# A three-layer graph attention kernel: double-buffered loads, a split float32r projection in layer A, no copies by DMA, and new orders of work

### What does this kernel compute?

```python
# A
Wh = x @ W
e = leaky_relu(e_i[:, :, None] + e_j[:, None, :], 0.2)
attention = softmax(where(adj == 0, -1e9, e), axis=2)
x1 = layernorm(x + elu(attention @ Wh))
# B, C: gat_layer(x, mask, W, a_src, a_dst, bias), mask = (adj > 0) | eye
xl = (x @ W).reshape(B, N, H, F)
attn = softmax(where(mask, leaky_relu(asrc + adst, 0.2), -1e9), axis=1)
out = einsum('bsdh,bshf->bdhf', attn, xl) + bias
# whole
h = elu(gat_layer(x1, mask, W1, ...))          # B
out = layernorm(x1 + gat_layer(h, mask, W2, ...))  # C
```

### Which lines change?

- The loads of x transposed, x, adj and adj transposed get two buffers each, with a semaphore for each buffer; all four are issued for the batch that enters, and wait for the readers of the batch two earlier.
- The mask of B and C (`gate_bc`) and x1 + b2 (`x1b`) get three buffers each that both layers read; the two copies by DMA are gone.
- The projection of layer A is done as in B and C: ScalarE makes the high part (`high_a`), GpSimd the low part (`low_a`), and TensorE three float32r products for each pair of 128-row blocks.
- The orders of the steps on all engines, and the PSUM banks they use, are new; the last batch leaves in iteration NB + 5 and not NB + 4. The bank's release is tracked by a list (`take_bank`) and not by a table.

```diff
-            for i in range(NB + 4):
+            for i in range(NB + 5):
...
             def load_xT(t):
                 if active(t):
-                    if t.later:
-                        for tile in range(NT):
-                            sp.wait_ge(A.s_lin[tile][0], t.last())
-                    sp.dma_start(xTin[:, :, :], xT_v[t.at]).then_inc(s_x, DMA)
+                    if t.at >= 2:
+                        sp.wait_ge(s_loA, t.this() - 2)
+                    sp.dma_start(xTin[t.at % 2][:, :, :], xT_v[t.at]).then_inc(s_x[t.at % 2], DMA)
...
-                x1_to_c(t3)
-                load_adjT(t1)
-                gate_to_c(t2)
-                store(t4)
+                store(t5)
...
+            def low_a(t):
+                if active(t):
+                    pool.wait_ge(s_hiA, t.this())
+                    if t.later:
+                        for tile in range(NT):
+                            pool.wait_ge(A.s_lin[tile][0], t.last())
+                    pool.tensor_tensor(A.inl[:, :, :], xTin[t.at % 2][:, :, :], A.inh[:, :, :].bitcast(F32), ALU.subtract)\
+                        .then_inc(s_loA, 1)
...
+            def high_a(t):
+                if active(t):
+                    act.wait_ge(s_x[t.at % 2], t.loaded())
+                    if t.later:
+                        act.wait_ge(s_loA, t.last())
+                        for tile in range(NT):
+                            act.wait_ge(A.s_lin[tile][0], t.last())
+                    nc.scalar.activation(A.inh[:, :, :], xTin[t.at % 2][:, :, :], ACT.Copy).then_inc(s_hiA, 1)
...
-            def gate_b(t):
-                if active(t):
-                    dve.wait_ge(s_adjT, t.this(DMA))
-                    if t.later:
-                        for s in B.s_max:
-                            dve.wait_ge(s, t.last())
-                        dve.wait_ge(s_g2c, t.last(DMA))
+            def make_gate_b(t):
+                if active(t):
+                    dve.wait_ge(s_adjT[t.at % 2], t.loaded())
+                    if t.at >= 3:
+                        for s in B.s_max + C.s_max:
+                            dve.wait_ge(s, t.this() - 3)
...
+            def take_bank(b, ended, t):
+
+                for s, count in held[b]:
+                    pe.wait_ge(s, count)
+                held[b] = [(s, t.this()) for s in ended]
...
-            def project_a(tile, b, t):
-                if active(t):
-                    bank_free(pe, b, A.s_v[tile][0], t)
-                    if t.first:
-                        pe.wait_ge(A.s_wab, 2 * A.KT)
-                    pe.wait_ge(s_x, t.this(DMA))
-                    for k in range(A.KT):
-                        last = nc.tensor.matmul(PS[b][:, 0:D + 2], xTin[:, k, tile * P:(tile + 1) * P], A.W[:, k, 0, :],
-                                                start=(k == 0), stop=(k == A.KT - 1))
-                    last.then_inc(A.s_lin[tile][0], 1)
-
             def project(L, tile, g, b, t):
...
-                    for s in [s_loB] if L is B else s_loC:
+                    for s in [s_loA] if L is A else [s_loB] if L is B else s_loC:
...
+                spread(B, 0, 4, t3)
+                weigh(A, 1, 1, t2)
+                transpose_weights(C, 0, 3, t5)
+                weigh(A, 0, 6, t2)
+                project(B, 1, 1, 7, t3)
+                project(B, 0, 1, 3, t3)
+                if t3.first:
+                    column_sums(3, B.s_v[0][1])
+                weigh(C, 0, 1, t5)
+                spread(B, 1, 0, t3)
+                weigh(C, 1, 3, t5)
+                project(C, 0, 0, 7, t4)
+                project(A, 0, 0, 6, t1)
+                project(A, 1, 0, 5, t1)
+                project(C, 1, 0, 4, t4)
+                transpose_weights(B, 0, 6, t3)
+                transpose_weights(B, 1, 7, t3)
+                spread(C, 0, 0, t4)
+                spread(A, 0, 5, t1)
+                weigh_head(0, 3, t3)
+                transpose_weights(B, 2, 7, t3)
+                transpose_x1(1, t2)
+                weigh_head(1, 3, t3)
+                weigh_head(2, 2, t3)
+                transpose_weights(B, 3, 7, t3)
+                project(B, 0, 0, 4, t2)
+                project(B, 1, 0, 0, t2)
+                transpose_weights(A, 0, 6, t1)
+                weigh_head(3, 2, t3)
```

More of the change, by code:

```diff
@@ L40, in this, with loaded @@
         return (self.at + 1) * step
+    def loaded(self):
+        return (self.at // 2 + 1) * DMA
     def last(self, step=1):
@@ L92, in gat_kernel @@
             L.W = sb("W" + L.name, [P, L.KT, L.H, L.F + 2])
-        for L in (B, C):
+        for L in LAYERS:
             L.Wh = sb("Wh" + L.name, [P, L.KT, L.H, L.F + 2], F32R)
             L.Wl = sb("Wl" + L.name, [P, L.KT, L.H, L.F + 2], F32R)
[L98 to L101, removed]
+        xTin = [sb(f"xTin{i}", [P, A.KT, N]) for i in range(2)]
+        xres = [sb(f"xres{i}", [P, NT, D]) for i in range(2)]
+        adj_in = [sb(f"adj_in{i}", [P, NT, N], I32) for i in range(2)]
+        adjT_in = [sb(f"adjT_in{i}", [P, NT, N], I32) for i in range(2)]
+        gate_a = sb("gate_a", [P, NT, N], BF16)
+        gate_bc = [sb(f"gate_bc{i}", [P, NT, N], BF16) for i in range(3)]
         for L in LAYERS:
             n = L.name
[L104 to L107, removed]
+            L.inh = sb("inh" + n, [P, L.KT, N], F32R)
+            L.inl = sb("inl" + n, [P, L.KT, N], F32R)
             L.V = sb("V" + n, [P, NT, L.H, L.F + (2 if L is B else 3)])
@@ L125, in gat_kernel @@
         x1 = sb("x1", [P, NT, D])
-        x1b = sb("x1b", [P, NT, D])
-        x1c = sb("x1c", [P, NT, D])
+        x1b = [sb(f"x1b{i}", [P, NT, D]) for i in range(3)]
         ehid = sb("ehid", [P, B.H, N])
@@ L140, in gat_kernel @@
                 sem(k + L.name) for k in ("weights_loaded_", "score_columns_", "weights_rounded_", "weights_split_"))
-        s_x, s_xr, s_adj, s_adjT = (sem(n) for n in ("xT_loaded", "x_loaded", "adj_loaded", "adjT_loaded"))
-        s_out, s_g2c, s_x2c = sem("out_stored"), sem("gate_to_c"), sem("x1_to_c")
+        s_x, s_xr, s_adj, s_adjT = (
+            [sem(f"{n}{i}") for i in range(2)] for n in ("xT_loaded", "x_loaded", "adj_loaded", "adjT_loaded"))
+        s_out = sem("out_stored")
         s_gA, s_gB, s_diag = sem("gateA_made"), sem("gateB_made"), sem("gateB_diagonal")
@@ L218, in load_xT @@
                 if active(t):
-                    if t.later:
-                        for tile in range(NT):
-                            sp.wait_ge(A.s_lin[tile][0], t.last())
-                    sp.dma_start(xTin[:, :, :], xT_v[t.at]).then_inc(s_x, DMA)
+                    if t.at >= 2:
+                        sp.wait_ge(s_loA, t.this() - 2)
+                    sp.dma_start(xTin[t.at % 2][:, :, :], xT_v[t.at]).then_inc(s_x[t.at % 2], DMA)
             def load_adj(t):
                 if active(t):
-                    if t.later:
-                        sp.wait_ge(s_gA, t.last())
-                    sp.dma_start(adj_in[:, :, :], adj_v[t.at]).then_inc(s_adj, DMA)
+                    if t.at >= 2:
+                        sp.wait_ge(s_gA, t.this() - 2)
+                    sp.dma_start(adj_in[t.at % 2][:, :, :], adj_v[t.at]).then_inc(s_adj[t.at % 2], DMA)
             def load_adjT(t):
                 if active(t):
-                    if t.later:
-                        sp.wait_ge(s_gB, t.last())
-                    sp.dma_start(adjT_in[:, :, :], adjT_v[t.at]).then_inc(s_adjT, DMA)
+                    if t.at >= 2:
+                        sp.wait_ge(s_gB, t.this() - 2)
+                    sp.dma_start(adjT_in[t.at % 2][:, :, :], adjT_v[t.at]).then_inc(s_adjT[t.at % 2], DMA)
             def load_residual(t):
                 if active(t):
[L238 to L242, removed]
-                if active(t):
[L244 to L249, removed]
-                if active(t):
[L251 to L255, removed]
+                    if t.at >= 2:
+                        sp.wait_ge(s_t0, t.this() - 2)
+                    sp.dma_start(xres[t.at % 2][:, :, :], x_v[t.at]).then_inc(s_xr[t.at % 2], DMA)
             def store(t):
@@ L262, in body @@
             def body(i):
-                t0, t1, t2, t3, t4 = i.batch(0), i.batch(1), i.batch(2), i.batch(3), i.batch(4)
+                t0, t1, t2, t3, t4, t5 = i.batch(0), i.batch(1), i.batch(2), i.batch(3), i.batch(4), i.batch(5)
                 load_adj(t0)
-                load_residual(t1)
+                load_adjT(t0)
+                load_residual(t0)
                 load_xT(t0)
-                x1_to_c(t3)
-                load_adjT(t1)
-                gate_to_c(t2)
-                store(t4)
+                store(t5)
             sp.dma_start(A.W[:, :, 0, 2:D + 2], w0.rearrange("(k p) f -> p k f", p=P)).then_inc(A.s_wld, DMA)
@@ L327, in residual @@
                     pool.wait_ge(s_y0, t.this())
-                    pool.wait_ge(s_xr, t.this(DMA))
-                    pool.tensor_tensor(y0[:, :, :], y0[:, :, :], xres[:, :, :], ALU.add).then_inc(s_t0, 1)
```

(208 more changed lines are left out.)

54 lines of the change are left out of this document (9 added, 45 removed).

### What did one profiled run look like?

The page is one execution under the profiler, slowest core; times in us unless marked ns, Lnnn a source line. Parts: engine busy times, 40 slices in busy tenths (PEclk is TensorE's granted clock), DMA queues, the critical chain, the costliest instruction groups (busy, mean ns, idle before and its releaser), DMA issues. The chain is left out here.

```text
span 720.7 us, 17574 instructions
## 1 busy us (share of the span) xinstructions
PE 650.2 (90%) x4104; PEld 569.4 (79%) x4104; DVE 603.4 (84%) x2368; ACT 484.5 (67%) x1219; POOL 450.3 (62%) x810
## 2 busy tenths in 40 slices
PE   2478999999999999999899999999999999999883
PEld 1367788888888888888788888888888888888772
DVE  3566789989988989988889999899999889888862
ACT  1245777776777777787677776777777777777551
POOL 0215666766667766766667666666677666666752
PEclk9588999999999999999999999999999999999996
DMA  7211112322232213222232223222222123222111
GB/s 216 68 38 59 53 40 95 97 89 67 96 97 95 71 64 97 96 89 67 96 96 81 68 82 96 88 69 96 96 96 89 62 79 94 71 88 67 53 37 44
DMA packets 56085, 58.41 MB, mean 81 GB/s; under 512 B 3760, under 2 KB 51504, under 8 KB 55984
## 3 DMA queue, kind: packets, MB, share of 16 engines
q1 hardware_dynamic: 53152, 55.06, 23.7%
q10 hardware_dynamic: 2832, 2.23, 1.0%
HBM read 36.31 MB, written 8.39 MB: 62 GB/s over the span
## 5 line engine op out<-in xcount | busy, mean ns | idle before, releaser
L346 POOL TENSOR_SCALAR probB<-probB,rdenB 128x256 f32<-128x256 f32 x256 | 119.2, 478 | 101.9 <-DVE rdenB L654 97.8
L428 ACT ACTIVATE probB<-probB,shiftB 128x256 f32<-128x256 f32 x256 | 127.4, 500 | 66.8 <-DVE probB L637 54.1
L873 PE MATMUL PS<-probTB,VB 128*128 128x256 f32 x512 | 126.9, 389 | 0.0
L637 DVE SCALAR_TENSOR_TENSOR probB<-PS,VB,gatedB 128x256 f32<-128x256 f32 x256 | 110.6, 474 | 0.3 <-issue 0.2
L873 PEld LDWEIGHTS PS<-probTB,VB 128*128 128x128 f32 x512 | 91.1, 193 | 17.3 <-ACT probTB L439 8.5
L357 POOL TENSOR_TENSOR inlC<-hidT,inhC 128x512 fp32r<-128x512 f32 x64 | 82.1, 1283 | 24.7 <-ACT inhC L484 24.7
L595 DVE CUSTOM_DVE_ANT_0 gatedB<-PS,gateB 128x256 f32<-128x256 f32 x256 | 93.6, 421 | 2.8 <-issue 0.3
L814 PE MATMUL PS<-WA,xTin 128*128 128x258 f32 x256 | 65.8, 401 | 21.4 <-DMA xTin<-in_x_t_dram 21.2
L329 POOL TENSOR_TENSOR y<-y,xres 128x512 f32<-128x512 f32 x32 | 41.0, 1282 | 69.7 <-DVE y L659 69.7
L829 PE MATMUL PS<-WhB,inhB 128*128 128x260 f32 x256 | 78.2, 305 | 7.0 <-DVE inlB L668 7.0
L829 PE MATMUL PS<-WhC,inhC 128*128 128x258 f32 x256 | 78.1, 305 | 1.0 <-ACT VA L418 1.0
(11 more groups left out here) (98 smaller groups left out, 1651.4 us busy)
## 6 DMA issues: line engine op xcount, KB each, us to landing
adj_in<-in_adj_dram SPq DMA_DIRECT2D x32, 256.0 KB, 3.0
xTin<-in_x_t_dram SPq DMA_DIRECT2D x32, 256.0 KB, 3.7
xres<-in_x_dram SPq DMA_DIRECT2D x32, 256.0 KB, 3.2
adjT_in<-in_adj_t_dram SPq DMA_DIRECT2D x32, 256.0 KB, 2.9
x1c<-x1b SPq DMA_DIRECT2D x32, 256.0 KB, 2.3
out_dram<-res SPq DMA_DIRECT2D x32, 256.0 KB, 2.1
gateC<-gateB SPq DMA_DIRECT2D x32, 128.0 KB, 2.0
WB<-in_L_gnn_W_dram ACTq DMA_DIRECT2D x2, 256.0 KB, 5.8
```

The lines of the kernel that those rows point to most:

```text
L346: last = pool.tensor_scalar(B.prob[h][:, k, :], B.prob[h][:, k, :], B.rden[:, k, h:h + 1], 1.0, ALU.mult, ALU.mult)
L428: last = nc.scalar.activation(L.prob[h][:, k, :], L.prob[h][:, k, :], ACT.Exp, bias=L.shift[:, k, h:h + 1], accum_out=den[:, k, h:h + 1] i ...
L637: last = nc.vector.scalar_tensor_tensor(out=L.prob[h][:, k, :], in0=PS[b][:, (h % 2) * N:(h % 2 + 1) * N], scalar=L.V[:, k, h, 1:2], in1=L ...
L873: last = nc.tensor.matmul(PS[b][:, o:o + N], B.V[:, k, h, 2:B.F + 2], B.probT[h][:, k, :], start=(k == 0), stop=(k == NT - 1))
```

### How long did it take before?

| | before |
|---|---|
| time, median of 3 runs | 724.78 us (724.01 to 726.85) |
| the profiled execution's own time | 722.46 us |
| its span | 720.7 us |
| PE busy | 650.2 us (90%) |
| PE weight load busy | 569.4 us (79%) |
| DVE busy | 603.4 us (84%) |
| ACT busy | 484.5 us (67%) |
| POOL busy | 450.3 us (62%) |
| GpSimd waiting for rdenB | 97.8 us |
| TensorE waiting for the load of xTin | 21.2 us, 15 times |

### Did it help?

New time over old: 0.955, so faster.

The changed kernel takes 692.25 us (median of 4 runs, 691.87 to 692.53) against 724.39 us: a ratio of 0.955 (95% interval 0.953 to 0.958), 32.1 us less. The profiled execution took 692.11 us, its span is 690.4 us.

What follows compares the result with a forecast made beforehand. The prediction took TensorE to bound the kernel, busy 387.5 of 400 us. It took 20.5 us off 724.8 us for A's projection and the input wait, and added 2 us at the start: about 706 us, range 697 to 719.

Steps and rivals of the forecast that it cites:

- the order only as a risk: New step order on TensorE and VectorE: a new 1 us wait per batch gives about 738 us; slower by over 0.5%: 0.09.
- TensorE sets the pace: Steady state: TensorE, busy 387.5 of 400 us, bounds the kernel, so time taken from its list or wait is gained.
- The float32r products, 12 us: A's projection on TensorE: twelve float32r products need 1.44 us for 1.82, 0.38 us less per batch, 12 us in 32.
- Well under 19 us busy: Added high and low parts raise ScalarE and GpSimd to 15.3 and 15.1 us per batch, well under 19.
- The wait for the transposed input, 10 us: TensorE's wait for its input, 6.3 us in 20 batches or 10 us in 32; two buffers let the load run ahead.
- The period: 19.4 us: Steady state: period per batch falls from 20.0 to about 19.4 us, 19 to 22 us over 32 batches.
- The start: 2 us more: At the start: some 2 us more for splitting the weights and first input of A.
- its two terms: On TensorE: A's projection, 0.38 us less per batch (12 us in 32), and the transposed input's wait (10 us in 32).
- DMA copies give nothing by themselves: The DMA copies ran behind the scenes, so removing them gives nothing by itself.
- VectorE as the next bound: VectorE keeps 18.0 us per batch and becomes the next bound, so nothing under about 18.5 us is to be had.

### Why was the prediction right in the sign and wrong in the size?

The main cause of the measured 32 us is the new order of the steps, which the prediction gave no gain at all: it named the order only as a risk. Put alone against the kernel before (A's projection plain, one buffer for each load, copies gone, new orders), it gives 36 us: 686.85 us against 722.77. The removal of the copies in the old orders gives nothing (725.14 against 725.70 us). The other two parts of the change bring nothing on top: with the second buffers as well the time is 689.56 us, 2.7 us more, and with the split of A as well it is 692.25 us (that last step is within the noise between the two sets of runs).

**"TensorE sets the pace", so that the gain is what TensorE's own list and wait lose: this is the step that failed.** It was read from 387.5 us busy in 400 us. But with A's projection plain in the new order, TensorE has about 0.3 us per batch more to do and the quiet period (that of most batches) is the same, 19.25 us. From the start of C's first projection block to the transposes of B's weights behind both layers' projections it takes 4.82 us with the plain and 4.51 us with the split projection. Where that time went is seen behind it: summed over 17 batches, from each transpose of B's weights to the next start on TensorE, it is 1.88 us per batch with the plain projection and 2.16 us with the split one. What one step gave back, the in-order engine spent at the next. A high busy share on an engine that hands work back and forth says that it is nearly full, not that it sets the period. The Trainium skill, page "Perfetto Trace Analysis", section "Identifying the Most-Contended Engine", says that the share of matmul time is no good measure of how near TensorE is to its limit, because matmuls are pipelined, and points to the share of weight loads, among others. By that rule the trace agrees that there was room: weight loads filled 343.1 of the 400 us before, and 362.4 us with the new order and the plain projection.

**The float32r products, 12 us: the size on TensorE was nearly right (1.44 us for 1.82 by the starts in one trace, 0.31 us less in the new order), the worth was not.** In the old order, with the loads early, the split made the kernel 13 us slower (731.55 against 718.38 us). About 4 us of that lie at the start. For the rest the trace shows GpSimd's extra 1.28 us pushing another of its instructions onto a tiny one of VectorE, which then takes 0.43 us longer, as much as the quiet period grew; no run tests this alone. "Well under 19 us busy" was taken to mean that GpSimd's work is free; what counts is where in the period it falls.

**The wait for the transposed input, 10 us: oversized.** Early double-buffered loads alone gave 4 us. The load came late because SyncE issues it behind the store of an older batch, not for want of a buffer, and the rest of the wait went on to the next waits. In the new order the projection comes almost a batch after the load, and one buffer does as well as two.

**The period: 19.4 us was forecast and 19.40 us measured, but from 20.42 us, not from 20.0.** Counting 40 low parts in 400 us rounds to whole batches, and GpSimd's residual adds, one per batch, show 20.42 us over 28 batches. The slip does not enter the forecast time, which takes 20.5 us off the measured 724.8, or 0.64 us per batch. The period fell by 1.02 us: 0.38 us more per batch, or 12 us of the 14 between the forecast of 706 and the measured 692 us. That the new period was hit is chance: its two terms were worth little or nothing, the order, counted as neutral, gave it all, and it was taken off a period that was too short.

**The start: 2 us more were forecast for the split.** The fourth residual add starts 1.1 us earlier than before. In the new order it starts at 89.2 us with one buffer, at 92.9 with two, and at 94.3 with the split as well: the split's own 1.4 us are near the forecast, and the second buffers cost 3.7 us that it did not have.

**"DMA copies give nothing by themselves"** held. VectorE as the next bound was not reached, so it is not tested: it has 18.4 us of busy time per batch before (360.4 in 19.6 batches) and 18.05 after, in periods of 20.42 and 19.40 us.

What in the order did it is shown only in part. Before, VectorE's time contains 0.72 us per batch in which a tiny instruction (topA, 0.88 for 0.16 us) is held while GpSimd adds b2 to x1. The same add lies between the variance of A and its normalisation, for which the transposes, ScalarE and in the end VectorE wait (0.9 us per batch for inhB, ScalarE's high part for layer B). A second ring of nearly the same length seems to run through the store, the load issued behind it and TensorE. Moving the add alone (copies gone) gave 733.50 us, the early loads alone 718.38 us, both together 700.83 us: 22 of the 36 us, with one GpSimd step and the loads. That neither does it alone and both do speaks for two rings. The other 14 us were not taken apart; that kernel has a new held instruction of its own, the mask under the moved add (1.12 us on average for 0.42 us), which may be part of them.

What sets 19.25 us now is read from the trace, not tested. VectorE has one gap of 0.87 us per batch, before the first maxima of B. VectorE's low part of B and those maxima in the changed kernel:

```profile
316.92 0.68 DVE L652 TENSOR_TENSOR inlB<-PS,inhB 128x512 fp32r<-128x512 f32 x1
...
321.30 0.42 DVE L579 CUSTOM_DVE_ANT_0 gatedB<-PS,gate_bc 128x256 f32<-128x256 f32 x1 [0.87 <-issue]
```

and on TensorE the first product of B's projection and the spread of B's scores:

```profile
317.75 0.36 PE L811 MATMUL PS<-WhB,inhB 128*128 128x260 f32 x1
...
320.57 0.60 PE L825 MATMUL PS<-ident,VB 128*128 128x128 f32 x4
```

The gap ends when TensorE has spread B's scores. From the end of the low part (317.60) TensorE's projection of B, transposes for A, the last head and the spread take 3.7 us, and VectorE works without a gap from those maxima to the next low part, 15.5 us. That the two add up to the period is so by construction; what speaks for this ring is that no wait is seen in either part, and the projection of A is not in it.

### What carries over to other kernels?

In a software pipeline of in-order engines, measure the period over many batches before pricing anything, and follow the ring that closes it: a wait that is taken away is worth only what the next longest ring leaves. Two changes that give -4 and +8 us alone can give -22 us together. Look for tiny instructions with long records, and see what GpSimd does at that time: work that is moved or added there can cost more than its own length.

### What did the runs show of the hardware?

Some VectorE instructions that read only SBUF are held while GpSimd runs an instruction on two tiles, up to its end. It was seen at three places: topA (the tiny instruction that forms the top score of A, two inputs) 0.87 us (0.16 without), topB (the same for B) 0.59 us (0.16), and the making of the mask, one integer input, 1.07 us (0.42). Between 100 and 600 us all 25 records of topA before, and all 24 of topB that met such an instruction in the kernel with the loads early and A's projection split but the old order, end within 0.03 us of GpSimd's; the mask has 0.42 us of its own to do and ends 0.28 us after. Two runs moved GpSimd's add away from topA, and it fell to 0.18 us on average. VectorE instructions that read a PSUM bank and one SBUF tile are not held: gatedC (the masked scores of C) beside the same add takes 0.42 us as ever. Nor is a reciprocal with one SBUF input (rdenB, 0.16 us beside the residual add).

Beside GpSimd's normalisation, which works on one tile, the tiny instructions are seldom held. In the kernel before, right behind the add:

```profile
305.88 0.14 DVE L623 SCALAR_TENSOR_TENSOR shiftA<-topA,amaxA 128x2 f32<-128x2 f32 x1
305.95 0.15 DVE L612 SCALAR_TENSOR_TENSOR topC<-amaxC,VC 128x2 f32<-128x2 f32 x1
```

Both have two SBUF inputs, and GpSimd normalises A until 306.47 us. In single batches of other kernels such an instruction took 0.35 to 0.42 us there. The mask beside the normalisation of C took 0.48 us on average before, and GpSimd pays too: that normalisation takes 0.66 us on average where it meets VectorE's mask, and 0.55 us where it does not.

The Trainium skill, page "GPSIMD Engine Reference", section "1. Specifications", says that GpSimd shares its SBUF interfaces with VectorE and contends with instructions that have two SBUF inputs or use a 2-port mode. The runs agree with it for GpSimd's instructions on two tiles, where the wait lasts to the end of GpSimd's instruction, up to 0.7 us on average; for shiftA and topC beside the normalisation, with two SBUF inputs each, they show no contention. The held time is in the busy time of VectorE, and the view of waits does not show it.
